# An LSTM solved by sweeps on 8 cores: loads split evenly over two queues, sweep 0 written out, and H made in its own slot

**Profile.** The page is one execution under the profiler, slowest core; times in us unless marked ns, Lnnn a source line. Parts: engine busy times, 40 slices in busy tenths (PEclk is TensorE's granted clock), DMA queues, the critical chain, the costliest instruction groups (busy, mean ns, idle before and its releaser), DMA issues.

```text
span 115.9 us, 1992 instructions; the slowest of 8 cores (112.5 to 115.9 us)
## 1 busy us (share of the span) xinstructions
PE 88.3 (76%) x657; PEld 63.2 (55%) x658; DVE 100.1 (86%) x246; ACT 88.8 (77%) x224; POOL 4.1 (4%) x29
## 2 busy tenths in 40 slices
PE   5705799948896874999888889886688887659940
PEld 1303546525664563787666667765467664445730
DVE  0573348999999999959999999999999999998992
ACT  0671497669999896869997898886688999999520
POOL 7000140000000000000000000000000000000000
PEclk9999999999999999599999999999999999999997
DMA  1898300000000000000000000000000000000031
GB/s 50 170 267 276 144 0 0 0 0 8 3 0 0 0 0 0 6 0 0 0 0 0 6 3 0 0 0 0 3 6 0 0 0 0 0 6 0 0 119 64
DMA packets 2266, 3.27 MB, mean 28 GB/s; under 512 B 456, under 2 KB 1488, under 8 KB 2256
## 3 DMA queue, kind: packets, MB, share of 16 engines
q1 hardware_dynamic: 1536, 1.84, 5.3%
q10 hardware_dynamic: 720, 1.32, 4.3%
HBM read 2.63 MB, written 0.52 MB: 27 GB/s over the span
## 4 chain that ended last, share of the span: by engine, by line
DVE 44%; ACT 22%; PE 14%; DMA 9%; issue 8%; ACTq 1%; DVEq 0%
DVE cell L475 15%; DMA x_rows<-x 9%; DVE product L463 6%; PE Z L278 6%; ACT gates L393 5%; PE Z L883 5%; DVE H L491 4%; ACT gates L390 4%; DVE H_int L487 4%; ACT tanh_cell L414 3%; ACT forget L409 3%; DVE delta L516 3%; ACT gates L396 3%; ACT tanh L414 2%; PE Z L291 1%
## 5 line engine op out<-in xcount | busy, mean ns | idle before, releaser
L278 PE MATMUL Z<-delta,wh_round 128*128 128x256 f16 x352 | 47.9, 281 | 13.7 <-DVE delta L503 4.9
L278 PEld LDWEIGHTS Z<-delta,wh_round 128*128 128x128 f16 x352 | 32.7, 100 | 26.9 <-DVE delta L503 8.2
L390 ACT ACTIVATE gates<-Z 128x256 f32<-128x256 f32 (+1 forms) x52 | 20.2, 388 | 8.2 <-PE Z L278 4.9
L463 DVE TENSOR_TENSOR product<-gates 128x256 f16<-128x256 f16 (+1 forms) x40 | 13.6, 340 | 6.6 <-ACT gates L396 6.3
L396 ACT ACTIVATE gates<-Z 128x512 f16<-128x512 f32 x24 | 14.6, 610 | 1.3 <-PE Z L883 1.2
L475 DVE TENSOR_TENSOR_SCAN cell<-gates,cell,product 128x256 f32<-128x256 f16 (+1 forms) x20 | 14.9, 746 | 0.1
L414 ACT ACTIVATE tanh_cell<-cell 128x256 f32<-128x256 f32 x28 | 11.7, 419 | 3.7 <-DVE cell L475 3.3
L475 DVE TENSOR_TENSOR_SCAN cell<-gates,product 128x256 f32<-128x256 f16 (+1 forms) x20 | 13.7, 685 | 0.1
L399 ACT ACTIVATE gates<-Z 128x768 f32<-128x768 f32 x16 | 13.0, 811 | 0.0
L414 ACT ACTIVATE tanh<-cell 128x256 f16<-128x256 f32 x24 | 10.2, 426 | 3.4 <-DVE cell L475 3.0
L883 PE MATMUL Z<-x_high,wx_high 128*128 128x256 f16 x32 | 7.4, 415 | 4.8 <-DVE wx_high L522 4.8
(11 more groups left out here) (90 smaller groups left out, 120.8 us busy)
## 6 DMA issues: line engine op xcount, KB each, us to landing
wx<-Wx SPq DMA_DIRECT2D x2, 256.0 KB, 6.4
wx<-Wx ACTq DMA_DIRECT2D x2, 256.0 KB, 7.0
wh<-Wh SPq DMA_DIRECT2D x1, 512.0 KB, 10.0
wh<-Wh ACTq DMA_DIRECT2D x1, 512.0 KB, 11.3
x_rows<-x SPq DMA_DIRECT2D x1, 256.0 KB, 3.4
x_rows<-x ACTq DMA_DIRECT2D x1, 256.0 KB, 10.4
out<-y_rows SPq DMA_DIRECT2D x1, 256.0 KB, 2.6
out<-y_rows SPq DMA_DIRECT2D x2, 128.0 KB, 1.8
```

Of the source, the lines that this page charges most:

```text
L278: mm = nc.tensor.matmul(z_of(b, target, g), gate_w(w, k, g, target), moved, start=False, stop=True, skip_group_check=True)
L390: nc.scalar.activation(gate_of(tiles, b, c, G), z_of(b, c, G), ACT.Tanh, scale=DOWN).then_inc(s.gate_done[b][c], 1)
L463: nc.vector.tensor_tensor(out=made, in0=gate_of(tiles, b, c, I), in1=gate_of(tiles, b, c, G), op=ALU.mult).then_inc(s.product_made[b][c], 1)
```

**Timings so far.**

| | before |
|---|---|
| time, median of 3 runs | 117.38 us (116.39 to 117.39) |
| the profiled execution | 117.66 us, span 115.9 us on core 6 (all cores 112.5 to 115.9) |
| busy, share of the span | DVE 100.1 us (86%), ACT 88.8 (77%), PE 88.3 (76%), POOL 4.1 (4%) |
| the chain that ended last | DVE 44%, ACT 22%, PE 14%, DMA 9% (all of it x_rows from x), issue 8% |
| VectorE, one of each, us | scan 0.68 to 0.75, product (16-bit) 0.29, H_int 0.41, delta 0.23 to 0.29, wh_round 0.69, wx_low 1.22, bias into Z (2) 0.87 |
| ScalarE, one of each, us | tanh of the cell 0.43 (f16), gates 0.39 (256 columns) and 0.61 (512), square of 512 columns 0.62 |
| us from issue to landing | x_rows on the SP queue 3.4, on the ACT queue 10.4; Wx 6.4 and 7.0; Wh 10.0 and 11.3 |

**Reference program.**

```python
def reference(x, h0, Wx, Wh, b):          # x (8, 512, 256), h0 (8, 256), Wx and Wh (256, 1024)
    xW = einsum('ntd,dg->ntg', x, Wx) + b
    def step((h, c), xw_t):
        a = xw_t + h @ Wh
        i, f, o = sigmoid(a[:, :256]), sigmoid(a[:, 256:512]), sigmoid(a[:, 512:768])
        g = tanh(a[:, 768:])
        c = f * c + i * g
        h = o * tanh(c)
        return (h, c), h
    return x + scan(step, (h0, 0), xW)     # over the 512 time steps
```

**Patch.** Loads: each queue takes a block of x, then one k of the output and cell gates' half of Wx, then the same k of the other half, then half of Wh. A partition of x_rows now holds two neighbouring rows, and the transposes write every second column. Both blocks of x are transposed ahead of the products, and twelve matmuls of zeros by zeros follow before the first product. Sweep 0 of VectorE is written out by hand. From sweep 1 on the 16-bit H of a unit follows the product of the next unit, for both halves c. wh_low is made in four pieces; wh_half, x_low and low_H change their turns. The squares of x give way to its largest magnitude, made by VectorE among the roundings of Wx; the squares of Wh go to the end of ScalarE's work. On TensorE the last transpose of y comes ahead of the squares of Wx.

```diff
+
+WARM = 12
...
         pe.wait_ge(x_in[b], 16)
         for k in range(KD):
             for r in range(ROWS_B):
-                at = k * W + r * P
-                mm = nc.tensor.transpose(XT_BANK[b][:, at:at + P], x_rows[:, b * ROWS_B + r, k * P:(k + 1) * P],
+
+                mm = nc.tensor.transpose(XT_BANK[b][:, k * W + r:(k + 1) * W:ROWS_B], x_rows[:, b * ROWS_B + r, k * P:(k + 1) * P],
                                          ident[:, :])
         mm.then_inc(xT_made, 1)
...
-            pe.wait_ge(wh_low_made, C)
+            pe.wait_ge(wh_low_made, 2 * C)
...
+    def pe_change_squares(pe, n, sweeps):
-        for n, sweeps in enumerate((range(LOW_TO + 1, SWEEPS - 2), [SWEEPS - 2])):
-            pe_gram(n, n == 0, [sent(m, c, slice(2 + r * P, 2 + (r + 1) * P)) for m in sweeps for c in range(C)
-                                for r in range(ROWS)])
+        pe_gram(n, n == 0, [sent(m, c, slice(2 + r * P, 2 + (r + 1) * P)) for m in sweeps for c in range(C)
+                            for r in range(ROWS)])
...
     def act_wh_squares(act, n):
+
         k, half = divmod(n, 2)
         act.wait_ge(wh_in[k], 16)
-        act_squares(act, BLOCKS + n, wh[:, k, half * 2 * HID:(half + 1) * 2 * HID])
-
-    def act_x_squares(act, b):
-        act.wait_ge(xT_copied, b + 1)
-        act_squares(act, b, xT[b][:, :, :].rearrange("p k t -> p (k t)"))
+        nc.scalar.activation(square_of[n][:, :], wh[:, k, half * 2 * HID:(half + 1) * 2 * HID], ACT.Square,
+                             accum_out=squares[:, 3 + BLOCKS + n:4 + BLOCKS + n]).then_inc(wh_squared, 1)
...
+    def dve_x_most(dve, b):
+
+        dve.wait_ge(xT_copied, b + 1)
+        nc.vector.tensor_reduce(squares[:, 3 + b:4 + b], xT[b][:, :, :].rearrange("p k t -> p (k t)"), axis=AX.X,
+                                op=ALU.max, apply_absolute_value=True).then_inc(x_most_found, 1)
...
+    def dve_wh_low(dve, k, half):
+        columns = slice(half * 2 * HID, (half + 1) * 2 * HID)
         dve.wait_ge(wh_half_made, 1)
-        nc.vector.scalar_tensor_tensor(out=wh_low[:, k, :], in0=wh[:, k, :], scalar=0.5 * UP, in1=wh_half[:, k, :],
-                                       op0=ALU.mult, op1=ALU.subtract).then_inc(wh_low_made, 1)
+        nc.vector.scalar_tensor_tensor(out=wh_low[:, k, columns], in0=wh[:, k, columns], scalar=0.5 * UP,
+                                       in1=wh_half[:, k, columns], op0=ALU.mult, op1=ALU.subtract).then_inc(wh_low_made, 1)
...
+        dve.wait_ge(wh_squared, 4)
+        dve.wait_ge(x_most_found, BLOCKS)
...
-                      x[b * W:(b + 1) * W, :].rearrange("(r p) d -> p r d", p=P)).then_inc(x_in[b], 16)
+                      x[b * W:(b + 1) * W, :].rearrange("(p r) d -> p r d", p=P)).then_inc(x_in[b], 16)
...
             load_x(sp, 0)
-            for k in range(KD):
-                load_wx(sp, IF, k)
+            load_wx(sp, OG, 0)
+            load_wx(sp, IF, 0)
             load_wh(sp, 0)
...
             act.dma_start(b_rows[:, :], b_in_dram.rearrange("(r n) -> r n", n=P)).then_inc(b_in, 16)
-            for k in range(KD):
-                load_wx(act, OG, k)
             load_x(act, 1)
+            load_wx(act, OG, 1)
+            load_wx(act, IF, 1)
 
             nc.scalar.activation(spare[:, :], nc.const_aps.tensor(0.0, [P, 1], F32), ACT.Sigmoid)
             load_wh(act, 1)
-            act_x_high(act, 0)
-            act_xT(act, 0)
+            for b in range(BLOCKS):
+                act_x_high(act, b)
+                act_xT(act, b)
             act.wait_ge(bT_copied, 1)
             act.wait_ge(zeros_made, 1)
             act_start_z(act, *UNITS[2], [G, O, I, F])
...
-                if following == turns[0]:
-                    act_x_high(act, 1)
-                    act_xT(act, 1)
                 if now:
                     m, b, c = now
                     act_tanh_cell(act, main, m, b, c, m < CHEAP, m >= BY_TANH)
@@ -743,18 +744,17 @@
                     act_out_gate(act, *following[1:])
                 if following and following[0] >= BY_TANH:
                     act_forget(act, main, *following)
+                if now and now[0] == LOW_FIRST[0] and now[2] == 0 or now and now[0] == LOW_FIRST[1] and now[2] == 1:
+                    act_low_H(act, *now[1:])
                 if following == turns[1]:
                     act_start_z(act, *UNITS[-1], [G, O])
-                if now in turns[4:6]:
-                    act_x_squares(act, turns.index(now) - 4)
-                if now in turns[8:10]:
-                    act_wh_squares(act, turns.index(now) - 8)
-                if now in turns[12:14]:
-                    act_wh_squares(act, 2 + turns.index(now) - 12)
-                if now and turns.index(now) - 2 in range(LOW_FROM * 4, LOW_FROM * 4 + 4):
-                    act_low_H(act, *turns[turns.index(now) - 2][1:])
-            for b in range(BLOCKS):
-                act_y(act, main, b)
+                if following == turns[-1]:
+                    act_wh_squares(act, 0)
+            act_y(act, main, 0)
+            act_wh_squares(act, 1)
+            act_y(act, main, 1)
+            for n in range(2, 4):
+                act_wh_squares(act, n)
...
             for b, c in UNITS[:2]:
                 dve_start_z(dve, b, c, [G, O, I, F])
-            for half in (OG, IF):
+            for b, half in enumerate((OG, IF)):
                 for k in range(KD):
                     dve_wx_high(dve, half, k)
+                dve_x_most(dve, b)
+
+
+            def product(*unit):
+                dve_product(dve, main, *unit, True, False)
+
+            def scan(*unit):
+                dve_scan(dve, main, *unit, True, False)
+
+            def h(*unit):
+                dve_H(dve, main, *unit, True, False)
+
+            product(0, 0, 0)
+            scan(0, 0, 0)
+            dve_wx_low(dve, 0)
+            product(0, 0, 1)
+            scan(0, 0, 1)
+            h(0, 0, 0)
+            product(0, 1, 0)
+            dve_delta(dve, 0, 0, 0)
+            dve_start_z(dve, *UNITS[-1], [I, F])
+            dve_wh_round(dve, 0)
+            h(0, 0, 1)
+            dve_wh_round(dve, 1)
+            dve_delta(dve, 0, 0, 1)
+            scan(0, 1, 0)
+            product(0, 1, 1)
+            h(0, 1, 0)
+            scan(0, 1, 1)
+            dve_delta(dve, 0, 1, 0)
+            dve_wx_low(dve, 1)
+            h(0, 1, 1)
+            product(1, 0, 0)
 
             turns = [(m, b, c) for m in range(SWEEPS) for b, c in UNITS]
-            dve_product(dve, main, *turns[0], True, False)
-            for last, now, following in zip([None] + turns, turns, turns[1:] + [None]):
+            for last, now, following in zip(turns[3:], turns[4:], turns[5:] + [None]):
                 m, b, c = now
                 dve_scan(dve, main, m, b, c, m < CHEAP, m >= BY_TANH)
-
-                if m < CHEAP and c > 0:
-                    dve_H(dve, main, *last, True, False)
-                if last and last[0] < SWEEPS - 1:
+                if last[0] < SWEEPS - 1:
                     dve_delta(dve, *last)
                 if following:
                     dve_product(dve, main, *following, following[0] < CHEAP, following[0] >= BY_TANH)
-                if now == turns[0]:
-                    dve_start_z(dve, *UNITS[-1], [I, F])
-                if now in turns[1:3]:
-                    dve_wh_round(dve, turns.index(now) - 1)
-                if now in turns[3:5]:
-                    dve_wx_low(dve, turns.index(now) - 3)
-                if now in turns[8:10]:
-                    dve_x_low(dve, turns.index(now) - 8)
-                if now == turns[10]:
+                if now in turns[8:12:2]:
+                    dve_x_low(dve, now[1])
+                if now == turns[12]:
                     for k in range(C):
                         dve.wait_ge(wh_round_made[k], 1)
                     nc.vector.tensor_scalar(out=wh_half[:, :, :], in0=wh_round[:, :, :], scalar1=0.5 * UP,
                                             scalar2=None, op0=ALU.mult).then_inc(wh_half_made, 1)
                     dve_h0_square(dve)
-                if now in turns[12:14]:
-                    dve_wh_low(dve, turns.index(now) - 12)
-                if last and last[0] == LOW_TO:
+                if now in turns[14:22:2]:
+                    dve_wh_low(dve, *divmod((turns.index(now) - 14) // 2, 2))
+                if last[0] == LOW_TO:
                     dve_low_change(dve, *last[1:])
-                if last and last[0] == SWEEPS - 1:
+                if last[0] == SWEEPS - 1:
                     dve_yT(dve, main, SWEEPS, *last[1:])
-                if m >= CHEAP or c > 0:
-                    dve_H(dve, main, m, b, c, m < CHEAP, m >= BY_TANH)
+                dve_H(dve, main, m, b, c, m < CHEAP, m >= BY_TANH)
             dve_yT(dve, main, SWEEPS, *turns[-1][1:])
...
             pe_transpose_x(pe, 0)
             pe.wait_ge(bT_copied, 1)
+            pe.wait_ge(zeros_made, 1)
+            pe_transpose_x(pe, 1)
```

(41 more changed lines are left out.)

**Forecast.** VectorE was taken to bound the kernel from the first cell update to sweep 5. The first scan of sweep 1 at 23.2 us instead of 26.1 gains 2.9, sweeps and tail unchanged: 114.6 us, range 112.9 to 116.3.

**Effect.** About level: a run takes 0.49% more time than it did.

The changed kernel took 117.71 us (median), the kernel before 117.11 beside it: ratio 1.0049, 95% interval 1.0032 to 1.0066. It is slower by half a per cent, where 114.6 us was forecast.

The account below looks back on a forecast made before the run.

Parts of the forecast that it names:

- The landing of the loads: At the head: both blocks of x land by about 5 us, the last half of Wx rounded at about 9.8 instead of 10.6.
- The start of the first product: At the head: twelve warming matmuls of 4 us from 6.6, eight products to 11.3, first cell product near 11.9, 0.7 us earlier.
- The queue of VectorE through sweep 0: From first cell product to the scan of sweep 1: 11.3 us of work without holes, so that scan starts at 23.2.
- the 2.9 us forecast: Whole gain, at the next scan after sweep 0's queue: 23.2 us, against 26.1 before with the remaining wx_low counted.
- H in its own slot: Sweeps 1 to 5: saves the stall between H and its delta, but makes a loop with little slack; no net change.
- the 0.15 that the prediction named as its danger: Sweeps: new loop adds 0.15 us in each of 20 turns, 3 us; with slow warming matmuls 119 us; slower given 0.04.
- The tail: End of the kernel: keeps its length, with the squares of Wh falling into holes of ScalarE.

**Why the prediction was wrong.**

**The main cause.** The rearranged sweep 0 wins 1.6 us on the median core, and two other parts of the same change give it back: block 1 of x goes ahead of half of Wx in the load queue, which makes the first scan 1.3 us late, and low_H (the 16-bit copy of the H of sweep 4) is made just before TensorE needs it, which costs 1.28 us around the start of sweep 7. With the new loads alone the kernel before took 117.5 us, 0.7% more than unchanged. With low_H alone put back the changed kernel was level with the one before (ratio 0.999, 0.9951 to 1.0028, instead of 1.0049). With Wx ahead of block 1 again, block 1 transposed later and low_H back it took 115.0 us, 2.0% less than the kernel before. Even then the first scan came at 13.78 us on the median core, against 13.12 in the kernel before: the warming matmuls, and the largest magnitude of x between the roundings of Wx, stand ahead of it, and their shares weren't measured apart.

**The landing of the loads: wrong, the step that failed first.** The prediction had both blocks of x landed by 5 us, and the last half of Wx rounded at about 9.8 us. Measured on the slowest core: block 1 of x was transposed at 8.36, and the last rounding ran from 12.20 to 12.63 us. Equal loads on both queues didn't bring all sooner: 256 KB that the first unit doesn't need were put ahead of 512 KB that it does. The issue-to-landing time of the Wx on that queue rose from 7.0 to 9.1 us. In the kernel before, this wait for block 1 looked like the first thing to remove, as it led the chain, but the unit that starts everything needs Wx whole and only block 0 of x. The Trainium skill says the same of the queues ("DMA: Bandwidth & Descriptors", section "Issuing engines are not separate DMA queues"): loads of different issuing engines share the same DMA engines. The trace agrees in so far as the even split brought the last bytes little sooner: the two loads of Wh landed 9.9 and 10.6 us after their issue, before 10.0 and 11.3.

**The start of the first product: 11.9 us forecast, 14.98 measured**, on the slowest core. The warming matmuls were sized right at 4 us (4.21) but began at 9.23 us, not 6.6, since the transposes of the late block 1, at 8.36 us, stood ahead of them in TensorE's queue. The products of Wx behind them started 0.65 us after Wx was ready. (The sum itself had them end at 10.3 us, where 6.6 and 4 make 10.6.) Still they aren't the loss. Without them the first scan came 0.35 us earlier, but the sixteen products behind took 3.59 us instead of 1.92, and the kernel took 118.1 us, 0.8% more.

**The queue of VectorE through sweep 0: the length right, in part by luck; the gain 0.6 us too large.** 11.3 us were summed from the first cell product to the scan of sweep 1, as busy times laid end to end without holes; from 14.98 to 26.00 are 11.0. The busy times do add up to 11.3, but VectorE stood idle for 0.9 us between them, and instructions that follow each other overlap by 0.08 to 0.10 us, 1.2 us in all: two things left out that cancel. The gain was reckoned against the slowest core of the kernel before. Sweep 0 took 11.94 us there, from its first scan to that of sweep 1, and 10.80 us on the median core. So 2.2 of the 2.9 us forecast were to come from sweep 0, and the median core got 1.6: 0.43 us shorter, with one more wx_low of 1.2 us in it.

**H in its own slot, "no net change": roughly right, sized 0.6 us too kindly.** With the old slot put back sweeps 1 to 5 took 33.63 us instead of 34.26, and the kernel 116.75 us. Without the H of half 0 behind the scan of half 1, VectorE waits for tanh: the H of half 1 starts 0.38 us after the product ahead of it instead of 0.20. That is 0.03 us in each of 20 turns, not the 0.15 that the prediction named as its danger. That sweeps 1 to 5, less their wx_low, still took as long as in the kernel before must be due to the other moves in them; those weren't tried one by one.

**low_H: not in the sum at all.** The prediction puts the moved low_H on ScalarE at nothing and gives no reason. Before, the four low_H ran 2 turns behind their H of sweep 4, and TensorE did their products without a wait; afterwards TensorE waited 1.13 us and 1.17 us for them. With low_H put back, the stretch from the last scan of sweep 6 to the third of sweep 7 took 4.98 us again instead of 6.26. It is a wait on an engine that isn't the bottleneck, but its products stand at the front of TensorE's queue, ahead of those that the gates need.

**The tail: right.** From the last scan to the end are 7.94 us before and 7.92 after on the median core, with three squares of Wh in it.

**What to carry to other kernels.**

Order loads by what the first unit of work needs whole, not by equal bytes on each queue and not by what leads the chain in the old profile: here the wait for the operand needed second was cheap beside the one for the operand needed first. When an engine that takes its queue in order, as TensorE did here, gets a small helper product, make its operand several turns early; waiting at the front of the queue it holds up everything behind it. When a large rearrangement moves the time little, cut both traces at a recurring instruction (here the scans) and compare the stretches on every core: gain and loss show at once. The stretch into sweep 7 differed by no more than 0.02 us between the cores of one execution; the first scan differed by up to 2 us, so for the head one core isn't enough.

**What the runs showed that was not expected.**

TensorE worked at two speeds at the start, and the granted clock of the rows shows only one of the two. Without the warming matmuls sixteen products took 3.59 us and the 24 behind them 4.79, with a granted clock of 1.00 in every stretch from 8 to 30 us of that core; with warming sixteen took 1.92. In sweep 4 of the kernel before, where the granted clock was 0.50 (the lower level, 1.2 GHz), eight such products took 1.91 us. So by their durations the slow ones at the start ran at the lower level too, though the row says full speed; at the start durations are to be read, not this row. Why the row misses it stays open. The Trainium skill gives the spacing of 512-column matmuls as 427 ns at the lower level and 216 ns at the upper ("TensorE: Matmul & The Clock Gate", section "Wait — 56ns, not 53.3ns?"); the first warming matmuls of the changed kernel agree, their weight loads start 0.43 us apart.

The warmth was then partly lost. TensorE idled 3.24 us ahead of the last unit of sweep 0, and its 8 products took 1.87 us. The windows of the changed kernel's slowest core (us, busy and count of PE, PEld, DVE, ACT, POOL, granted clock, DMA share, GB/s) show the dip behind that idle time:

```profile
14.00:18.00 4.00, 2.70 (x21) 1.62 (x19) 2.95 (x6) 3.69 (x11) 1.86 (x16) 1.00 0.00 0
18.00:22.00 4.00, 2.06 (x10) 1.49 (x11) 3.74 (x11) 1.71 (x6) 0.00 (x0) 0.62 0.00 0
22.00:26.00 4.00, 4.00 (x22) 2.79 (x20) 3.42 (x9) 3.00 (x9) 0.00 (x0) 0.52 0.00 0
26.00:30.00 4.00, 3.25 (x29) 2.42 (x26) 3.65 (x10) 3.27 (x10) 0.00 (x0) 1.00 0.02 6
```

At 0.52, close to the lower level, 24 products took 4.85 us. It cost this core about half a microsecond: its second half of sweep 0 took 4.59 us, the median core's 4.27 and that of the three cores with the highest mean granted clock (0.992 to 0.994) 4.13 to 4.14. Such a dip in sweep 4, on three cores of the kernel before, cost 1.3 us. Why some cores dip there and others don't stays open.
